# At most two of the row transfers of a mixture-of-experts layer in flight

**Profiler page.** One profiled execution on the slowest core, in us unless ns is written; L12 is line 12 of the kernel. 1 busy time (PEld: TensorE's weight loads), 2 busy tenths in 40 slices (PEclk: granted clock), 3 DMA queues, 4 the chain that ended last, 5 costly groups with the idle time before them and its releaser, 6 DMA issues. The chain is left out here.

```text
span 4509.7 us, 92116 instructions
## 1 busy us (share of the span) xinstructions
PE 3394.1 (75%) x29495; PEld 2548.4 (57%) x29495; DVE 2657.3 (59%) x5541; ACT 2412.1 (53%) x9505; POOL 2151.9 (48%) x2574
## 2 busy tenths in 40 slices
PE   7969879788889799952979534674999757297366
PEld 5646545567778588841656322563888524165366
DVE  5848669756567566657968673344555523688312
ACT  5949734344334477741459421343888646197144
POOL 3534269779744233330745127672333238554343
PEclk8969989889899899976989767897999979599578
DMA  6013300100000000000000601782000023200066
GB/s 91 2 28 49 40 22 1 48 1 1 1 12 2 24 5 5 4 3 3 3 14 12 100 22 51 217 239 95 0 0 0 0 90 122 46 2 2 25 246 242
DMA packets 365174, 210.52 MB, mean 47 GB/s; under 512 B 216196, under 2 KB 337309, under 8 KB 363525
## 3 DMA queue, kind: packets, MB, share of 16 engines
q1 hardware_dynamic: 351254, 180.74, 16.0%
q0 software_dynamic: 13568, 25.41, 1.6%
HBM read 156.47 MB, written 54.30 MB: 47 GB/s over the span
## 5 line engine op out<-in xcount | busy, mean ns | idle before, releaser
L2034 POOL TENSOR_TENSOR l3a_Sx<-l3a_Sx,l3a_sm 128x512 f32<-128x512 f32 x128 | 133.3, 1041 | 302.8 <-DVE l3a_sm L2191 302.8
L2034 POOL TENSOR_TENSOR l1x_Sx<-l1x_Sx,l1x_sm 128x512 f32<-128x512 f32 x128 | 133.3, 1041 | 290.8 <-DVE l1x_sm L2191 290.8
L2258 ACT ACTIVATE l1x_Sx<-l1x_Sx,l1x_nmx 128x128 f32<-128x128 f32 x512 | 199.3, 394 | 33.5 <-DVE l1x_nmx L2185 33.5
L2258 ACT ACTIVATE l3a_Sx<-l3a_Sx,l3a_nmx 128x128 f32<-128x128 f32 x512 | 199.5, 396 | 32.1 <-DVE l3a_nmx L2185 31.9
L3057 POOL DMA_INDIRECT l2f_sorted<-l2f_XS,l2f_idx x128 | 124.9, 975 | 150.5 <-SPq L2702 108.7
L1030 PEld LDWEIGHTS l0f_acc<-l0f_d_xk,l0f_d_Z 128*128 128x128 f32 x1024 | 124.9, 191 | 114.0 <-POOL l0f_d_Z L998 113.0
L2999 POOL DMA_INDIRECT l2f_results<-l2f_b_ys,l2f_b_xb x160 | 155.7, 973 | 70.1 <-DVE l2f_b_ys L2987 41.6
L492 ACT ACTIVATE l2x_Pr<-l2x_S,l2x_nmx 128x128 f32<-128x128 f32 x512 | 183.9, 424 | 0.5 <-DVE l2x_nmx L428 0.5
L914 ACT ACTIVATE l0x_Pr<-l0x_S,l0x_nmx 128x128 f32<-128x128 f32 x512 | 181.4, 403 | 3.5 <-DVE l0x_nmx L842 2.6
L492 ACT ACTIVATE l0a_Pr<-l0a_S,l0a_nmx 128x128 f32<-128x128 f32 x512 | 182.5, 404 | 0.5 <-DVE l0a_nmx L428 0.5
L492 ACT ACTIVATE l3f_Pr<-l3f_S,l3f_nmx 128x128 f32<-128x128 f32 x512 | 182.8, 408 | 0.0
(11 more groups left out here) (710 smaller groups left out, 11754.2 us busy)
## 6 DMA issues: line engine op xcount, KB each, us to landing
l3f_b_W<-in_l3f_we SPq DMA_DIRECT2D x72, 514.0 KB
l2f_b_W<-in_l2f_w SPq DMA_DIRECT2D x160, 192.0 KB
l3x_Mb<-l3x_dram_max SPq DMA_DIRECT2D x32, 512.0 KB
l2f_sorted<-l2f_blank SPq DMA_DIRECT2D x1, 10400.0 KB, 63.1
l2f_b_xb<-l2f_sorted SPq DMA_DIRECT2D x40, 260.0 KB
l2f_o_y<-l2f_results SPq DMA_DIRECT2D x8, 1024.0 KB
l3f_sorted<-l3f_blank SPq DMA_DIRECT2D x1, 4680.0 KB
l3f_b_xb<-l3f_sorted SPq DMA_DIRECT2D x18, 260.0 KB
```

Of the source, the lines that this page charges most:

```text
L2034: pool.tensor_tensor(quad(Sx, s, q), quad(Sx, s, q), bcast_in(sm[:, s, 4 * q:4 * q + 4], P), ALU.mult).then_inc(w_done, 1)
L2258: ins = nc.scalar.activation(Sx[:, s, h, :], Sx[:, s, h, :], ACT.Exp, bias=nmx[:, s, h:h + 1], accum_out=sm[:, s, h:h + 1])
```

**Starting point.**

- median of three runs: 4505.66 us
- the profiled execution's own time: 4511.51 us
- its span: 4509.7 us
- busy PE / DVE / ACT / POOL: 3394.1 / 2657.3 / 2412.1 / 2151.9 us
- busy in the 128 transfers of the scatter (L3057, POOL): 124.9 us
- software queue q0 of the DMA engines: 13568 packets, 25.41 MB, 1.6%

**Reference program.**

```python
logits = flat.astype(jnp.float32) @ router_w.T + router_bias
scores = jax.nn.softmax(logits, axis=-1)
topk_scores, topk_idx = jax.lax.top_k(scores, TOPK)      # TOPK = 4
topk_scores = topk_scores / jnp.clip(topk_scores.sum(axis=-1, keepdims=True), 1e-12, None)
h = jax.nn.silu(jnp.einsum('nd,ehd->neh', flat, gate_w)) * jnp.einsum('nd,ehd->neh', flat, up_w)
expert_out = jnp.einsum('neh,edh->ned', h, down_w)
sel = jnp.take_along_axis(expert_out, topk_idx[:, :, None], axis=1)
out = (sel * topk_scores.astype(flat.dtype)[:, :, None]).sum(axis=1)
out = out + jax.nn.silu(flat @ sgate_w.T) * (flat @ sup_w.T) @ sdown_w.T
```

**Patch.** For l2f, `scatter_tokens` gets two semaphores in place of one. Transfer n adds to semaphore n % 2 when it lands, and ahead of its issue GpSimd waits until that semaphore stands at 16 * (n // 2), that is, until all earlier transfers of the same parity have landed. Of 128 transfers, 126 get such a wait. l3f hands over a list of one semaphore and gets none.

```diff
 def scatter_tokens(pool, XS, idx, Xs, k, blocks, scattered):
 
+    ways = len(scattered)
     for b in range(NB):
         for i in range(k):
+            n = b * k + i
+            if ways > 1:
+                wait(pool, scattered[n % ways], 16 * (n // ways))
             pool.indirect_dma_start(Xs[:, :], bass.IndirectOffsetOnAxis(idx[:, i, b:b + 1], 0), XS[:, b, i, :], None,
-                                    bounds_check=blocks * P - 1, oob_is_err=False).then_inc(scattered, 16)
-    pool.wait_ge(scattered, 16 * NB * k)
+                                    bounds_check=blocks * P - 1, oob_is_err=False).then_inc(scattered[n % ways], 16)
+    for s in scattered:
+        pool.wait_ge(s, 16 * NB * k // ways)
...
-        C.l2f_scattered = ctx.enter_context(nc.semaphore("l2f_scattered"))
-        C.l3f_scattered = ctx.enter_context(nc.semaphore("l3f_scattered"))
+        C.l2f_scattered = [ctx.enter_context(nc.semaphore(f"l2f_scattered{i}")) for i in range(2)]
+        C.l3f_scattered = [ctx.enter_context(nc.semaphore("l3f_scattered"))]
```

**Forecast.** The prediction took GpSimd's l2f scatter to bound the kernel: 126 waits times 0.7 us is 88 us, taken as 82 us for sooner landings, so 4505.7 + 82 = 4588 us, range 4555 to 4610.

**Effect.** Run time went up by 0.86%.

The changed kernel takes 4550.3 us (median of ten runs, 4538.22 to 4567.86). The kernel before, run beside it, takes 4509.76 us (4504.68 to 4521.2). The ratio is 1.0086, with a 95% interval of 1.007 to 1.0103: the change costs some 40 us. The profiled execution after the change has a span of 4548.3 us, 38.6 us more than the one before (4509.7).

A forecast was written before the change was run, and what follows sets the result against it.

The forecast's parts named there:

- GpSimd's scatter lies on the path: At the l2f scatter, GpSimd alone sets the end, so every microsecond the scatter grows is a microsecond of the kernel.
- A lighter load pays nothing back to the shared experts: Shared experts finish far sooner, TensorE idling 71.58 us before the first expert block, so lighter load there can't pay back.
- The restart, 0.79 us: Before each waiting l2f transfer, an idle GpSimd needs 0.79 us to start again, paid in full behind a wait.
- The landing, counted from the end of the instruction: For each l2f transfer, 2.3 us counted from the end of GpSimd's 0.97 us: 3.2 to 3.3 us from start.
- The term: For each of 126 waiting l2f transfers, 2.0 us instead of 1.30: 0.7 us more, 88 us in all.
- change of stage: After the scatter's last landing, SyncE's next load is issued 1.3 us later, which a barrier between stages can fill.
- With fewer transfers in flight each may land a little sooner: In the l2f scatter, sooner landings with fewer transfers in flight: 82 us taken instead of 88.
- The strongest rival: At the l2f waits, 2.3 us from start, restart hidden, no wait binds: 4506 us; chance within 0.2% is 0.03.

**Why the direction was right and the size twice too large.**

The main cause of the loss is that with two transfers in flight the round trip of one sets GpSimd's pace, and GpSimd's scatter is all that the next stage waits for. A transfer lands 2.3 us after its start, the start that waits for it follows the landing by 0.77 us, and half of these 3.07 us is 1.54 us, against the 1.28 us that GpSimd needs without waits. In the changed kernel the median distance over two starts is 3.08 us (2.56 before), and the scatter takes 203.0 instead of 165.7 us: 37.3 of the 38.6 us by which the span grew.

The bound takes hardly any transfer out of flight. In the kernel before, a transfer already lands (2.3 us) before the second one after it starts (2.56 us): at 123 of its 128 starts at most one earlier transfer had not landed. What the bound adds is that this second start now waits for the landing and comes 0.77 us after it, at 3.07 instead of 2.56 us.

Point by point:

- **GpSimd's scatter lies on the path: right.** TensorE's wait for the sorted rows grew from 71.58 to 108.59 us, by 37.0 us, where the scatter grew by 37.3.
- **A lighter load pays nothing back to the shared experts: right.** In the first 102 us of the stage TensorE is busy for 90.17 us before and 90.15 after, while the traffic falls from 52 to 42 GB/s.
- **The restart, 0.79 us: right in size.** With a wait on a small operation of GpSimd's own in place of the landing, the gap was 0.78 us instead of 0.30. But it is not, as the forecast had it, the restart of an idle GpSimd alone: in 71 of the 126 transfers with a wait the landing came while GpSimd was still on the transfer between, and the start followed the landing by 0.77 us all the same.
- **The landing, counted from the end of the instruction: wrong, and this is the step that failed.** The forecast took the trace's 2.3 us as counted from the end of GpSimd's 0.97 us, which makes 3.25 us from the start, a round trip of 4.0 us and 2.0 us for each transfer. The 2.3 us count from the start. With one transfer in flight the starts lay 3.06 us apart (median), which leaves 2.3 us beside the restart; the kernel took 4757.81 us, 243 us more than before, where a round trip of 4.04 us would have cost 350. The term was 0.7 us for each transfer and measured 0.29 on average (1.598 against 1.305), so 82 us became about 40. The range, 4555 to 4610 us, rests on the same term, and 4550.3 us lies below it. (Its upper end is also a little off in itself: 2.1 us for each transfer give 4606.) The rows for it were there: the forecast read the last transfer's start at 2829.55 and the next load at 2834.12 us as a landing at 2832.8 and a change of stage of 1.3 us. In the trace that landing is at 2831.85, and the change of stage takes 2.3 us. The handover could be split either way, and the split was taken for evidence.
- **With fewer transfers in flight each may land a little sooner: wrong.** The forecast took 6 us off for it. The landing stays at 2.3 us in the median with three, two and one in flight.
- **The strongest rival was half true.** By it the 2.3 us count from the start and the restart is hidden, so that no wait binds and the time stays as it was. The landing is counted from the start, but the restart is not hidden, and 2.3 us with the restart give 1.54 us for each. The forecast should have been worked out for this mixture too: 126 times (1.54 - 1.30) is 30 us, of the 37.3 us that the scatter grew by.

The Trainium skill, page "Perfetto Trace Analysis", section "DMA Instruction — SWDGE (GPSIMD)", says that a DMA engine may begin with the descriptors before GpSimd has written the last, and that the profiled end of the instruction is that of writing them. The trace agrees with the second; the first doesn't happen with one transfer in flight, where GpSimd's instruction ended after 0.97 us and the transfer's first packet came 1.53 us or more after its start. The Trainium skill, page "DMA: Bandwidth & Descriptors", section "Anatomy of one DMA — SWDGE (gpsimd) path", gives about 2.0 us plus bytes / 436e3 for one transfer; an estimate by it for these 66,560 bytes is 2.15 us. The trace has 2.3 us from the start, 0.97 us of GpSimd's own work included, and so agrees within 0.15 us if the landing is counted from the start; counted from the end of the instruction the trace has 1.3 us.

That the number of waits is not what costs was shown twice. With three transfers in flight, 125 waits stayed and the kernel took 4514.35 us, ratio 0.9999 (0.9988 to 1.001) to the one before. With the same number of waits, but in only half the places and each time for both transfers before it, it took 4632.59 us, 118 us more.

The 203.0 us of the scatter are more than 127 x 1.54 = 196 us, and two things make up the rest. Single landings come late, 7 of 128 after more than 2.5 us and one after 3.8; worked out from each transfer's own landing, the pattern gives 200.3 us. One pause of 2.7 us that no wait explains is left. The kernel before has such things too, 8 landings after more than 2.5 us and one pause of 3.1 us, but nothing there waits for a landing before the end. Why single landings come late, and what the pause is, stays open.

**What to carry to other kernels.**

A bound of w transfers in flight costs nothing as long as the round trip divided by w is under the engine's own time for one, and what is above it is paid for each transfer: here 3.07 / 3 = 1.02 us is under 1.28 us and free, 3.07 / 2 = 1.54 us is not. The round trip is the time from the start of an issue to its landing plus the time from the landing to the start that it frees, so settle first from which moment the profile counts the landing. A wait isn't free because it is met before the engine is through with its work: here a landing had to come 0.77 us before the next start. And count what is in flight before you bound it: here hardly more than two ever were. If the engine that issues is what the next stage waits for, don't limit it unless a trace shows that its traffic slows something.

**What the runs showed that was not expected.**

- GpSimd starts an indirect transfer 0.30 us after it is through with the one before, but 0.77 to 0.78 us after what ends its wait, be that a landing or its own small operation, and behind a landing also when it was still busy at that moment.
- With one transfer in flight the first DMA packet came 1.53 us or more after the start of the transfer and the last ended at 1.89 us: most of the 2.3 us to the landing passes before the first packet.
- The landing of 66,560 bytes in rows of 520 bytes took 2.3 us in the median with one, two or three in flight; these transfers didn't slow each other.
- With two in flight the starts settle into no single pattern: distances of 1.28 and 1.8 us in turn, or of about 1.55 us each. Only their sum over two is steady, at 3.07 to 3.08 us.
